# Parameters, a bf16 identity and the causal mask carried in the x load; the mean row of the first residual built by products with partial sums

## The chip, the cores and the metric

One core of one Trainium2 chip runs the whole program. The metric is the device time of one execution in microseconds (us). Before the change the median of three timed runs is 85.83 us (85.80 to 85.87).

## The reference

A small perceiver layer over x of shape (2, 64, 1024), in three residual steps, each over a layer norm without weights. Both batches together are the 128 partitions of the kernel. Cut to what matters here:

```
q1 = fake_quant(layernorm(x));  q2 = fake_quant(ctx)      # to 0..255 and back
x  = x + q1 @ q2                                          # ctx: (2, 1024, 1024)
n  = layernorm(x)                                         # (x - mean) / sqrt(var + eps)
q, k = rope(n @ Wq.T), rope(n @ Wk.T);  v = n @ Wv.T      # 32 heads, 8 key heads
scores = where(causal, q k.T / sqrt(32), -inf)
x  = x + (softmax(scores) @ v) @ Wo.T
x  = x + layernorm(x) @ (qweight * scales).T + bias + 2 * lora
```

## The kernel before, in words

Every engine has its own list of instructions, written out by hand, and semaphores between them; nothing is scheduled by a tool, so the order in the code is the order on the engine. Three stretches matter.

**Front (0 to 13 us).** The sync engine's queue issues all large loads one behind another: x, seven pieces of ctx of 1 MB, the last piece of ctx in two halves, the constants for rotation and mask (L300), wk in two halves, wq[0], the two LoRA matrices, wq[1], wq[2], wv, wq[3], and later Wo and the rest. ScalarE's own queue issues two more at the start: the four quantisation parameters (`par`, L330) and the fp32 identity (`ident`, L331). VectorE takes the statistics of x, normalises and rounds it, and makes a bf16 copy of the identity (L560). TensorE first runs nine products on a constant tile that feed nothing (`keep_warm`, L748), then transposes the rounded x with the bf16 identity (L758).

**The cross product (13 to 26 us).** For each piece of ctx, as it lands, VectorE (and ScalarE for parts of the last two pieces) rounds it to bytes (L566, L362), and TensorE multiplies (L773) into two PSUM banks, `XP[0]` and `XP[1]`.

**The passage to attention (25.5 to 28.6 us).** VectorE forms the new residual `x1` in two halves, each with its row sums (L593). TensorE transposes half 0 (L800), writes the causal mask with an identity product into three of the four score banks (`open_scores`, L816), which the products q k.T later add to, and waits for the mean. VectorE writes the mean over 128 columns (`mean_wide`, L500), and TensorE transposes it (L807), so that every partition has minus the mean of every token in its row. Then VectorE adds that row to the transposed x1 to give `nT` (L505), in pieces of 2, 2 and 4 blocks, and TensorE starts the projections with wk and wq (L811), eight products of 256 columns and eight of 512 ahead of the first transposition back. ScalarE makes the bf16 mask (L372) and copies the transposed x1 out of PSUM (L376). From 28.56 us to the end TensorE works almost without a gap.

The few lines of the passage before, on VectorE and on TensorE:

```
dve.wait_ge(s_x1, 2);  mean_wide[:, :] = (psum0 + psum1) * (-1/E)     # L500, 128x128
dve.wait_ge(s_nt, 2);  nT[k:k+n] = x1T[k:k+n] + MTP                   # L505
transpose_x1(0); pe.wait_ge(s_mb, 1); open_scores(2), (3), (0)
transpose_mean(); transpose_x1(1); open_scores(1)
```

Of the kernel before, what the change touches and what calls it, by code (L numbers as in the profile page):

```python
# [23 lines left out]
HIGH_BYTE = 0x64  # L24
HALF_BASE = 1024.0
# [6 lines left out]
WARM_A, WARM_B, WARM_0 = 9, 3, 2  # L32
# [30 lines left out]
C_ID, C_COS, C_SIN, C_MASK = 0, P, P + DH, P + 2 * DH  # L63
C_ALL = P + 2 * DH + T
# [4 lines left out]
def build(nc, x, ctx_in, ctx_last, params, consts, wk_in, wv_in, wq_in, wo_in, qwT, aT, bT, bias, scales, out):  # L69
    with ExitStack() as es:  # L70
# [25 lines left out]
        par = sb("par", [P, 4], F32)  # L96
        sc = sb("sc", [P, 9], F32)
        z_u8 = sb("z_u8", [P, 1], U8)
        xs = sb("xs", [P, E], F32)
# [10 lines left out]
        identb = sb("identb", [P, P], BF16)  # L110
        maskb = sb("maskb", [P, A * G, T], BF16)
# [4 lines left out]
        mean_wide = sb("mean_wide", [P, P], F32)  # L116
        mean1 = mean_wide[:, 0:1]
# [51 lines left out]
        XP = [bank[2], bank[3]]  # L169
# [13 lines left out]
        s_par, s_cst, s_x = sem("par_loaded"), sem("ident_loaded"), sem("x_loaded")  # L183
        s_tabs = sem("rotary_and_mask_loaded")
# [11 lines left out]
        s_cb = sem("bf16_ident_ready")  # L196
        s_mb = sem("bf16_mask_ready")
# [93 lines left out]
        def _(sp):  # L291
            sp.dma_start(xs[:, :], x).then_inc(s_x, 16)
# [36 lines left out]
        def _(act):  # L329
            act.dma_start(par[:, :], params).then_inc(s_par, 16)  # L330
            act.dma_start(ident, consts[:, C_ID:C_ID + P]).then_inc(s_cst, 16)  # L331
# [18 lines left out]
            nc.scalar.activation(warm[:, :], warm[:, :], ACT.Sqrt).then_inc(s_warm, 1)  # L350
            deviation(0)
# [5 lines left out]
            nc.scalar.activation(q1T[:, :, :], XT[1][0][:, :].bitcast(BF16), ACT.Copy).then_inc(s_q1T, 1)  # L357
            act.wait_ge(s_fill[3], 1)
# [385 lines left out]
        def _(pe):  # L744
# [12 lines left out]
            for k in range(KT):  # L757
                last = nc.tensor.transpose(q1p[:, k * P:(k + 1) * P], q1[:, k * P:(k + 1) * P], identb[:, :])  # L758
# [312 lines left out]
```

## Time and profile before

| | us |
|---|---|
| median of three timed runs | 85.83 |
| the profiled execution, device time | 85.58 |
| its span, first to last instruction | 83.8 |
| TensorE busy | 71.9 |
| VectorE busy | 57.6 |
| ScalarE busy | 31.4 |
| GpSimd busy | 23.2 |

The profiled execution took 85.58 us, of which 83.8 us lie between its first and last instruction; it is 0.25 us under the median of the timed runs. Busy shares are averages: until about 25 us the loads of ctx set the pace, and behind 28.56 us TensorE does. The mean granted TensorE clock is 0.994 of full, and 1.00 in every stretch between 0 and 82 us; the rate at which the products are taken shows which of its two levels the engine is at.

### The profile page before, as it was taken

Reading aid. Unit: us, or ns where it says so; the run is one execution under the profiler, and the core shown is the slowest. Engines: PE = TensorE matmul, PEld = TensorE weight load, DVE = VectorE, ACT = ScalarE, POOL = GpSimd, SP = SyncE. Lnnn points to the kernel's source line nnn. Section 1 sums busy time; section 2 is a strip of 40 time slices with the busy share of each in tenths; the row PEclk is TensorE's granted clock in tenths of the full one; section 3 lists DMA queues with packets and bytes.
Section 4 is the critical chain, followed back from the end, with each engine's and each line's share of the span. In section 5 each row is a group of like instructions: output and inputs, shape, how many; then the busy total and the mean of one; then the engine's idle time right before and its main releaser. Section 6 shows DMA issues by size and latency. Waiting matters only on the chain.

```text
span 83.8 us, 1356 instructions
## 1 busy us (share of the span) xinstructions
PE 71.9 (86%) x530; PEld 43.6 (52%) x532; DVE 57.6 (69%) x117; ACT 31.4 (37%) x56; POOL 23.2 (28%) x17
## 2 busy tenths in 40 slices
PE   0019769998799999999999999799999999999940
PEld 0003152552365686445485557564876649778830
DVE  4488999997568666303608999979993529657870
ACT  2500343000376683001021963879647903460000
POOL 7990029910000002995000000300089800000000
PEclk9999999999999999999999999999999999999997
DMA  3899999999999999999999999991000000000032
GB/s 31 310 405 416 422 438 430 426 419 415 395 411 405 409 427 419 419 415 426 409 415 407 417 413 365 367 365 43 4 0 8 0 0 0 0 0 0 30 135 85
DMA packets 6023, 22.83 MB, mean 272 GB/s; under 512 B 641, under 2 KB 2305, under 8 KB 4481
## 3 DMA queue, kind: packets, MB, share of 16 engines
q1 hardware_dynamic: 5728, 22.68, 68.0%
q10 hardware_dynamic: 288, 0.07, 0.4%
q8 instruction: 4, 0.07, 0.3%
q14 instruction: 3, 0.02, 0.1%
HBM read 22.22 MB, written 0.52 MB: 271 GB/s over the span
## 4 chain that ended last, share of the span: by engine, by line
PE 64%; DMA 23%; SPq 5%; ACT 2%; DVE 2%; issue 1%
PE bank L811 25%; DMA raw<-ctx_last_dram 23%; PE bank L884 17%; PE bank L976 10%; SPq L296 4%; PE bank L842 2%; PE bank L853 2%; PE bank L866 2%; ACT v L406 1%; PE bank L894 1%; PE bank L773 1%; PE bank L816 1%; ACT ctxq L362 1%; PE bank L800 1%; DVE ctxq L715 1%
## 5 line engine op out<-in xcount | busy, mean ns | idle before, releaser
L884 PE MATMUL bank<-raw,turned 128*128 128x512 f32 (+2 forms) x48 | 15.2, 456 | 0.0
L811 PE MATMUL bank<-wq,nT 128*128 128x512 f32 x32 | 14.7, 595 | 0.0
L566 DVE TENSOR_SCALAR ctxq<-raw,sc,par 128x1024 uint8<-128x1024 f32 (+1 forms) x16 | 12.7, 849 | 2.3 <-DMA raw<-ctx_dram 1.5
L748 PE MATMUL bank<-warmb 128*128 128x512 bf16 x13 | 5.9, 609 | 6.1 <-DVE stats L532 5.9
L773 PE MATMUL bank<-ctxq,shift_parts 128*64 128x512 f16 (+1 forms) x72 | 10.4, 373 | 0.8 <-DVE ctxq L566 0.6
L884 PEld LDWEIGHTS bank<-raw,turned 128*128 128x128 f32 x48 | 8.6, 190 | 4.5 <-issue 3.9
L811 PEld LDWEIGHTS bank<-wq,nT 128*128 128x128 f32 x32 | 5.8, 190 | 5.5 <-issue 4.8
L475 POOL CAST qwa<-raw 128x2048 fp32r<-128x2048 int8 x3 | 5.6, 1895 | 7.9 <-DVE ctxq L650 7.9
L458 POOL TENSOR_SCALAR x0r<-xs,rowsum 128x1024 f32<-128x1024 f32 x1 | 5.1, 5130 | 5.5 <-DVE rowsum L579 5.5
L773 PEld LDWEIGHTS bank<-ctxq,shift_parts 128*64 128x64 f16 x72 | 3.7, 113 | 5.7 <-DVE ctxq L566 2.0
L362 ACT ACTIVATE ctxq<-raw,par,sc 128x256 uint8<-128x256 f32 (+1 forms) x5 | 3.0, 641 | 9.6 <-DMA raw<-ctx_dram 9.0
L773 PE MATMUL bank<-ctxq,q1T 128*64 128x512 f16 (+1 forms) x36 | 6.6, 363 | 0.0
L748 PEld LDWEIGHTS bank<-warmb 128*128 128x128 bf16 x14 | 1.7, 135 | 8.6 <-issue 8.6
L460 POOL CAST bF<-bTs 128x1024 fp32r<-128x1024 f32 x1 | 1.0, 1037 | 15.8 <-DMA bTs<-bT_dram 15.8
L287 POOL MEMSET ctxq<- 128x2048 f32 x3 | 5.3, 1807 | 0.0
L635 DVE TENSOR_REDUCE rmax<-bank 128x8 f32<-128x512 f32 x4 | 2.7, 686 | 3.6 <-PE bank L842 3.6
L976 PE MATMUL bank<-qwa,n_hi 128*128 128x288 f32 (+2 forms) x24 | 5.0, 332 | 0.0
L610 DVE TENSOR_TENSOR ctxq<-bank,rot_tab 128x512 f32<-128x512 f32 x2 | 1.4, 692 | 5.0 <-PE bank L811 4.9
L464 POOL TENSOR_TENSOR bF<-bTs,bF 32x1024 fp32r<-32x1024 f32 x2 | 4.8, 2376 | 0.2
L976 PE MATMUL bank<-qwa,n_lo 128*128 128x288 f32 (+2 forms) x24 | 4.6, 326 | 0.0
L811 PE MATMUL bank<-wv,nT 128*128 128x256 f32 x16 | 4.1, 379 | 0.0
L468 POOL CAST qwa<-aTs 128x128 fp32r<-128x128 f32 x1 | 0.3, 296 | 13.5 <-issue 13.5
(117 smaller groups left out, 116.8 us busy)
## 6 DMA issues: line engine op xcount, KB each, us to landing
raw<-ctx_dram SPq DMA_DIRECT2D x7, 1024.0 KB, 12.1
wq<-wq_dram SPq DMA_DIRECT2D x4, 1024.0 KB, 20.9
raw<-wo_dram SPq DMA_DIRECT2D x4, 1024.0 KB, 21.7
raw<-ctx_last_dram SPq DMA_DIRECT2D x2, 512.0 KB, 19.1
wk<-wk_dram SPq DMA_DIRECT2D x2, 512.0 KB, 21.1
wv<-wv_dram SPq DMA_DIRECT2D x1, 1024.0 KB, 19.0
raw<-qwT_dram SPq DMA_DIRECT2D x1, 1024.0 KB, 21.9
xs<-x_dram SPq DMA_DIRECT2D x1, 512.0 KB, 3.8
```

The costliest lines, as they stand in the source:

```text
L287: engine.memset(words, HALF_FILL).then_inc(s_fill[c], 1)
L296: sp.dma_start(raw_v[:, k], ctx_in[k]).then_inc(s_ctx[k], 16)
L362: nc.scalar.activation(ctx_bytes[:, u * E:(u + 1) * E, 0][:, cols], ctx_words(1, k, cols), ACT.Identity, scale=sc[:, 1:2], bias=par[:, Z2: ...
L458: nc.gpsimd.tensor_scalar(x0r[:, :], xs[:, :], rowsum[:, 1:2], 0.0, ALU.add, ALU.add).then_inc(s_x0r, 1)
L464: nc.gpsimd.tensor_tensor(bF[rows, :], bTs[rows, :], bF[rows, :], ALU.subtract).then_inc(s_bF, 1)
L475: nc.gpsimd.tensor_copy(*wide(piece)).then_inc(s_qwf, 1)
L566: nc.vector.tensor_scalar(to[:, cols], ctx_words(b, k, cols), sc[:, 1:2], par[:, Z2:Z2 + 1], ALU.mult, ALU.add).then_inc(s_u8, 1)
L748: nc.tensor.matmul(spare[:, 0:HALF], warmb[:, 0:P], warmb[:, :], start=True, stop=True)
L773: last = nc.tensor.matmul(XP[j][toks, at:at + c1 - c0], lhsT(toks), ctxq[:, at0 + c0:at0 + c1], start=(k == 0 and n == 0), stop=(k == KT - ...
L811: last = nc.tensor.matmul(dst, nT[:, k, :], weight(k), start=(k == 0), stop=(k == KT - 1))
L884: last = nc.tensor.matmul(WOP[j][:, 0:n], cT[:, k, :], wo_row[:, k, row0:row0 + n], start=(k == 0), stop=(k == KT - 1))
L976: last = nc.tensor.matmul(FFP[j][:, 0:width], src[:, k, :], qwa[:, k, first:first + width], start=(n == 0 and k == 0), stop=(n == 1 and k ...
```

## The change

- The load of x becomes one load of rows of 1124 words in place of 1024: x, the four parameters, a bf16 identity (64 words) and the bf16 causal mask (32 words). The two loads on ScalarE's queue are gone, and no copy to bf16 is made on the chip.
- The load of constants holds only the cosine and sine tables (64 words per row, 128 before), and stands behind the two loads of wk.
- The fp32 identity is made on ScalarE from the bf16 one, once, behind its copy of the transposed q1.
- The four products that write the mask into the score banks run ahead of the transposition of q1, in the place of four of the nine `keep_warm` products. The cross product moves to banks 0 and 1, since banks 2 to 5 hold the mask from then on.
- The mean row: TensorE multiplies each half's sums, spread over 128 columns as the stationary operand, by the fp32 identity (`spread_sums`), the first as soon as half 0 is there. VectorE makes the factor -1/E part of the step that forms `nT`, and computes the mean itself for one column only.

```
-WARM_A, WARM_B, WARM_0 = 9, 3, 2
+WARM_A, WARM_B, WARM_0 = 5, 3, 2
-C_ID, C_COS, C_SIN, C_MASK = 0, P, P + DH, P + 2 * DH
-C_ALL = P + 2 * DH + T
+C_ID, C_COS, C_SIN = 0, P, P + DH
+C_ALL = P + 2 * DH
+X_PAR, X_ID, X_MASK = E, E + 4, E + 4 + P // 2
+X_ALL = X_MASK + T // 2
...
-        mean_wide = sb("mean_wide", [P, P], F32)
-        mean1 = mean_wide[:, 0:1]
+        mean1 = mean[:, 1:2]
-        XP = [bank[2], bank[3]]
+        XP = [bank[0], bank[1]]
...
-            sp.dma_start(xs[:, :], x).then_inc(s_x, 16)
+            sp.dma_start(x_row[:, :], x).then_inc(s_x, 16)
...
-            sp.dma_start(cst[:, P:C_ALL], consts[:, P:C_ALL]).then_inc(s_tabs, 16)
             for c in range(2):
                 ks = slice(4 * c, 4 * c + 4)
                 sp.dma_start(wk[:, ks, :], wk_in[:, ks, :]).then_inc(s_wk[c], 16)
+            sp.dma_start(cst[:, P:C_ALL], consts).then_inc(s_tabs, 16)
...
-            act.dma_start(par[:, :], params).then_inc(s_par, 16)
-            act.dma_start(ident, consts[:, C_ID:C_ID + P]).then_inc(s_cst, 16)
...
+            nc.scalar.activation(ident, identb, ACT.Copy).then_inc(s_cst, 1)
...
-            act.wait_ge(s_tabs, 16)
-            nc.scalar.activation(maskb[:, :, :], cst[:, C_MASK:C_MASK + T].unsqueeze(1).to_broadcast([P, A * G, T]),
-                                 ACT.Copy).then_inc(s_mb, 1)
...
-                nc.vector.tensor_scalar(mean_wide[:, :], psum[:, 1, 0:1].to_broadcast([P, P]), psum[:, 1, 1:2], -1.0 / E,
+                nc.vector.tensor_scalar(mean1, psum[:, 1, 0:1], psum[:, 1, 1:2], -1.0 / E,
                                         ALU.add, ALU.mult).then_inc(s_mean, 1)
...
-                    nc.vector.tensor_tensor(nT[:, k:k + n, :], x1T[:, k:k + n, :],
-                                            MTP[:, 0:P].unsqueeze(1).to_broadcast([P, n, P]), ALU.add).then_inc(s_nT, 1)
+                    nc.vector.scalar_tensor_tensor(out=nT[:, k:k + n, :], in0=MTP[:, 0:P].unsqueeze(1).to_broadcast([P, n, P]),
+                                                   scalar=-1.0 / E, in1=x1T[:, k:k + n, :], op0=ALU.mult,
+                                                   op1=ALU.add).then_inc(s_nT, 1)
...
-            dve.wait_ge(s_cst, 16)
-            nc.vector.tensor_copy(identb[:, :], ident).then_inc(s_cb, 1)
...
-            pe.wait_ge(s_cb, 1)
+            pe.wait_ge(s_x, 16)
+            for r in range(R):
+                nc.tensor.matmul(SCO[r][:, :], identb, mask.unsqueeze(1).to_broadcast([P, A * G, T]),
+                                 start=True, stop=False, skip_group_check=True)
             pe.wait_ge(s_q1, 1)
...
+            def spread_sums(j):
+
+                last = nc.tensor.matmul(MTP[:, 0:P], psum[:, 1, j:j + 1].to_broadcast([P, P]), ident,
+                                        start=(j == 0), stop=(j == 1))
+                if j == 1:
+                    last.then_inc(s_nt, 1)
...
             transpose_x1(0)
-            pe.wait_ge(s_mb, 1)
-            for r in (2, 3, 0):
-                open_scores(r)
-            transpose_mean()
+            spread_sums(0)
+            pe.wait_ge(s_x1, 2)
+            spread_sums(1)
             transpose_x1(1)
-            open_scores(1)
```

TensorE's list in the passage, before the change: the transpositions of the two halves of x1 (`x`, L800), the mask products (L816), the mean (L807), and the first projection.

```order
L800 MATMUL bank<-cst,x 128x128 x4
L816 MATMUL bank<-maskb,identb 128x512 x3
L807 MATMUL bank<-cst,mean_wide 128x128
L800 MATMUL bank<-cst,x 128x128 x4
L816 MATMUL bank<-maskb,identb 128x512
L811 MATMUL bank<-wk,nT 128x256 x8
```

The same place after the change, where `psum` are the row sums of the two halves:

```order
L798 MATMUL bank<-cst,x 128x128 x4
L804 MATMUL bank<-cst,psum 128x128 x2
L798 MATMUL bank<-cst,x 128x128 x4
L811 MATMUL bank<-wk,nT 128x256 x8
```

All four mask products have left the passage, and the transposed mean has become two products with the sums.

The sync engine's queue from its start to wq[1], as a difference (`x_row` is the row with x, parameters, identity and mask; `cst` the constants):

```order
-L292 DMA xs<-x_dram 128x1024
+L292 DMA x_row<-x_dram 128x1124
 L296 DMA raw<-ctx_dram 128x2048 x7
 L299 DMA raw<-ctx_last_dram 128x1024 x2
-L300 DMA cst<-consts_dram 128x128
-L303 DMA wk<-wk_dram 128x1024 x2
+L302 DMA wk<-wk_dram 128x1024 x2
+L303 DMA cst<-consts_dram 128x64
 L308 DMA wq<-wq_dram 128x2048
```

The row of x is 100 words longer, and the constants are half as long and have moved behind wk; from wq[0] on the queue is the same.

## Rows read from the trace of the kernel before

**Rows 1.** The chain that ended last, merged: start, duration, what
```profile
5.24 19.52 DMA raw<-ctx_last_dram
...
25.53 0.92 PE bank L773 x12
...
27.04 0.65 PE bank L816 x3
27.69 0.29 PE bank L807
...
28.56 10.56 PE bank L811 x32
```

**Rows 2.** Timeline of the passage: start, duration, engine, line, operation, idle before
```profile
27.08 0.60 ACT L376 ACTIVATE turned<-bank 128x512 f32<-128x512 f32 x1 [0.68 <-PE bank L800]
27.17 0.08 DVE L593 DVE_READ_ACCUMULATOR x<-bank,sc,x0r 128x1 f32 x1
27.29 0.29 DVE L500 TENSOR_SCALAR mean_wide<-psum 128x128 f32<-128x128 f32 x1
27.63 0.33 PE L807 MATMUL bank<-cst,mean_wide 128*128 128x128 f32 x1
27.80 0.60 PE L800 MATMUL bank<-cst,x 128*128 128x128 f32 x4
28.00 0.76 DVE L505 TENSOR_TENSOR nT<-turned,bank 128x256 f32<-128x256 f32 x2 [0.42 <-PE bank L807]
29.06 0.69 DVE L505 TENSOR_TENSOR nT<-turned,bank 128x512 f32<-128x512 f32 x1 [0.31 <-ACT turned L376]
```

**Rows 3.** The same view, TensorE's weight loads around the arrival of wq[1]
```profile
34.67 0.19 PEld L811 LDWEIGHTS bank<-wq,nT 128*128 128x128 f32 x1 [0.24 <-issue]
35.38 0.33 PEld L811 LDWEIGHTS bank<-wq,nT 128*128 128x128 f32 x2 [0.52 <-DMA wq<-wq_dram]
35.96 0.19 PEld L811 LDWEIGHTS bank<-wq,nT 128*128 128x128 f32 x1 [0.24 <-issue]
```

**Rows 4.** DMA queues from 2 to 8 us: packets, MB, share of 16 engines
```profile
q1 hardware_dynamic: 349, 2.14, 87.6%
q10 hardware_dynamic: 288, 0.07, 5.2%
```

**Rows 5.** The same view from 8 to 20 us
```profile
q1 hardware_dynamic: 704, 5.11, 101.2%
```

**Rows 6.** Groups by line and shape: count, busy us, mean ns, idle before
```profile
L505 DVE TENSOR_TENSOR nT<-turned,bank 128x256 f32<-128x256 f32 x2 | 0.8, 418 | 0.4 <-PE bank L807 0.4
L715 DVE SCALAR_TENSOR_TENSOR ctxq<-bank,rs,raw 128x256 f32<-128x256 f32 x2 | 1.0, 484 | 0.4 <-PE bank L976 0.4
L560 DVE CAST identb<-cst 128x128 bf16<-128x128 f32 x1 | 0.2, 220 | 0.0
```

**Rows 7.** Timeline where VectorE first waits for ctx, and ScalarE's first share
```profile
19.70 1.54 DVE L566 TENSOR_SCALAR ctxq<-raw,sc,par 128x1024 uint8<-128x1024 f32 x2 [0.56 <-DMA raw<-ctx_dram]
22.25 0.82 ACT L362 ACTIVATE ctxq<-raw,par,sc 128x512 uint8<-128x512 f32 x1 [8.97 <-DMA raw<-ctx_dram]
```

**Rows 8.** The constant products of L748: duration ns min/median/max, first and last start
```profile
L748 PE MATMUL bank<-warmb x13: 379/631/634, 5.9 to 22.9; 128*128 128x512 bf16 x13
```

**Rows 9.** Timeline of TensorE where its rate rises, and at a later pause
```profile
12.01 1.49 PE L748 MATMUL bank<-warmb 128*128 128x512 bf16 x3
14.63 0.38 PE L773 MATMUL bank<-ctxq,shift_parts 128*64 128x512 f16 x2
52.29 0.66 PE L831 MATMUL bank<-cst,ctxq 128*128 128x128 f32 x4
53.41 0.67 PE L866 MATMUL bank<-ctxq,v 64*32 64x128 f32 x32 [0.46 <-ACT v L406]
```

**Rows 10.** Group of the output projection's products behind that pause: count, busy, mean ns
```profile
L884 PE MATMUL bank<-raw,turned 128*128 128x512 f32 x16 | 7.3, 599 | 0.0
```

**Rows 11.** The same view, the first projections' products
```profile
L811 PE MATMUL bank<-wq,nT 128*128 128x512 f32 x32 | 14.7, 595 | 0.0
```

More of the change, by code:

```diff
@@ L24 @@
 HIGH_BYTE = 0x64
+BF16_ONE = 0x3F80
 HALF_BASE = 1024.0
@@ L59, in unit, with build @@
     return k * B + b
-C_ID, C_COS, C_SIN, C_MASK = 0, P, P + DH, P + 2 * DH
-C_ALL = P + 2 * DH + T
+C_ID, C_COS, C_SIN = 0, P, P + DH
+C_ALL = P + 2 * DH
+X_PAR, X_ID, X_MASK = E, E + 4, E + 4 + P // 2
+X_ALL = X_MASK + T // 2
 S1, S2, Z1, Z2 = range(4)
-def build(nc, x, ctx_in, ctx_last, params, consts, wk_in, wv_in, wq_in, wo_in, qwT, aT, bT, bias, scales, out):
+def build(nc, x, ctx_in, ctx_last, consts, wk_in, wv_in, wq_in, wo_in, qwT, aT, bT, bias, scales, out):
     with ExitStack() as es:
@@ L95, in build @@
         cst = sb("cst", [P, C_ALL], F32)
-        par = sb("par", [P, 4], F32)
         sc = sb("sc", [P, 9], F32)
         z_u8 = sb("z_u8", [P, 1], U8)
-        xs = sb("xs", [P, E], F32)
+        x_row = sb("x_row", [P, X_ALL], F32)
+        xs, par = x_row[:, 0:E], x_row[:, X_PAR:X_ID]
+        identb, mask = x_row[:, X_ID:X_MASK].bitcast(BF16), x_row[:, X_MASK:X_ALL].bitcast(BF16)
         x0r = sb("x0r", [P, E], F32)
@@ L180, in build @@
         LUP = [bank[6], bank[2]]
-        s_par, s_cst, s_x = sem("par_loaded"), sem("ident_loaded"), sem("x_loaded")
-        s_tabs = sem("rotary_and_mask_loaded")
+        s_cst, s_x = sem("ident_ready"), sem("x_params_ident_and_mask_loaded")
+        s_tabs = sem("rotary_loaded")
         s_ctx = [sem(f"ctx{c}_loaded") for c in range(KT - 1 + len(LAST_PIECES))]
@@ L350, in _ @@
             nc.scalar.activation(warm[:, :], warm[:, :], ACT.Sqrt).then_inc(s_warm, 1)
+            act.wait_ge(s_x, 16)
             deviation(0)
@@ L536, in _ @@
             nc.vector.tensor_scalar(rs[:, 0, 0:1], mv[:, 1:2], EPS, None, ALU.add).then_inc(s_var, 1)
-            dve.wait_ge(s_par, 16)
             nc.vector.reciprocal(sc[:, 0:2], par[:, S1:S2 + 1])
@@ L757, in _ @@
             for k in range(KT):
-                last = nc.tensor.transpose(q1p[:, k * P:(k + 1) * P], q1[:, k * P:(k + 1) * P], identb[:, :])
+                last = nc.tensor.transpose(q1p[:, k * P:(k + 1) * P], q1[:, k * P:(k + 1) * P], identb)
             last.then_inc(s_q1t, 1)
@@ L793, in _ @@
                 last.then_inc(s_xp, 1)
-            pe.wait_ge(s_cst, 16)
+            pe.wait_ge(s_cst, 1)
             def transpose_x1(j):
@@ L802, in transpose_x1 @@
                 last.then_inc(s_nt, 1)
-            def transpose_mean():
-                pe.wait_ge(s_mean, 1)
-                nc.tensor.transpose(MTP[:, 0:P], mean_wide[:, :], ident).then_inc(s_nt, 1)
+            def spread_sums(j):
[3 more added lines that the diff above has]
+                    last.then_inc(s_nt, 1)
             def project(dst, weight, k0, k1):
@@ L812, in project @@
                 return last
-            def open_scores(r):
-                nc.tensor.matmul(SCO[r][:, :], identb[:, :], maskb[:, :, :].rearrange("p i t -> p (i t)"),
-                                 start=True, stop=False, skip_group_check=True)
             def queries(a, k0, k1):
@@ L1032 @@
     mask = _np.where(_np.tril(_np.ones((T, T), bool)), f(0), f(-1e30)).astype(f)
-    consts = _np.concatenate([_np.eye(P, dtype=f)] + [_np.tile(t, (B, 1)) for t in (cos, sin, mask)], 1)
+    consts = _np.concatenate([_np.tile(t, (B, 1)) for t in (cos, sin)], 1)
+    mask = (_np.tile(mask, (B, 1)).view(_np.uint32) >> 16).astype(_np.uint16).view(f)
+    ident = (_np.eye(P, dtype=_np.uint16) * _np.uint16(BF16_ONE)).view(f)
     def rows(n):
@@ L1046 @@
     arrays = {
-        "x": rows("x").reshape(P, E),
+        "x": _np.concatenate([rows("x").reshape(P, E), params, ident, mask], 1),
         "ctx": by_k[0:KT - 1],
         "ctx_last": _np.concatenate([by_k[KT - 1][:, :, cols].reshape(P, -1) for cols in LAST_PIECES], 1),
-        "params": params,
         "consts": consts,
```

4 lines of the change are left out of this document (removed).

## The prediction

> **What bounds the kernel now.** I read the chain of waits first. It has one transfer, the last half of ctx, which ends at 24.76 us; then some 3.7 us in which the engines hand on to each other; then TensorE from 28.56 us on, with one piece of 10.56 us for the 32 records of wk and wq [rows 1]. So a change can pay in three places: when ctx lands, in the passage, and behind 28.56 us.
>
> The timeline of the passage says what ended last there. The sums of the second half of x1 are there at 27.25 us (27.17 + 0.08). VectorE's wide mean runs from 27.29 to 27.58, TensorE's transposition of it from 27.63 to 27.96, VectorE's first nT starts at 28.00, and the first projection at 28.56 [rows 1, 2]. The three mask products end at 27.69 (27.04 + 0.65), and these ends are modelled with what is still in the array, so TensorE could take the mean at 27.63. The chain names them, but they lie in the wait for the mean: cover, not cost.
>
> Third, the weight loads of the projection. Record follows record at 0.43 us there (a product has two, each with its load), and a load usually starts one record ahead after 0.24 us of idle. At 35.38 us the load waited 0.52 us, and for the transfer of wq[1]. It came 0.28 us later than usual, but its record was due only at 35.53 (0.43 before the load at 35.96), so almost nothing was lost: the transfer is just in time [rows 3]. **This row decides here.** If everything ahead of it comes earlier and wq[1] does not, TensorE waits at this place for the whole difference.
>
> **The transfers.** The 16 DMA engines work without a pause from 3 us to past 50 us: 101.2% busy between 8 and 20 us, with 5.11 MB, which is 0.421 MB per us of engine time (5.11 / 12.14) [rows 5]. So what leaves the front of the queue brings all behind it forward.
> - Removed: ScalarE's queue (q10), 288 packets and 0.07 MB, 5.2% of 6 us = 0.312 us of the 16 engines [rows 4]. By bytes alone (66 KB) it would be 0.16 us.
> - Added: 400 bytes in each of 128 rows of x, 51 KB / 0.421 = 0.122 us [rows 5].
> - Constants: 33 KB fewer, 0.078 us at the same rate. They stand ahead of wq[1] before and after, behind ctx in both.
> - ctx lands 0.312 - 0.122 = 0.19 us earlier; lower end by bytes (16 KB) 0.04 us, upper end 0.31 if the longer rows cost nothing.
> - wq[1] lands 0.312 - 0.122 + 0.078 = 0.27 us earlier; lower end by bytes (49 KB) 0.12 us, upper end 0.39. I take 0.19 and 0.27, since the engine time of just those packets is a row, and is the nearest there is.
>
> The Trainium skill (DMA: Bandwidth & Descriptors, How a descriptor splits into AXI transactions) speaks against the long row: it says that a descriptor which does not start at a multiple of 256 bytes spends beats on bytes that nobody uses, and rows of 4496 bytes mostly start off such a multiple. As an estimate from that page: up to 149 beats a row against 128, so up to 0.20 us more for x in place of 0.122, which would leave 0.19 us for wq[1]. No row here shows such a transfer.
>
> **The front.** x may land a little later, having 10% more bytes, or a little earlier, having no second queue beside it. I put it at nothing: VectorE later waits 0.56 us for ctx [rows 7], and gains 0.22 us more there as the copy of the identity goes [rows 6]. With ctx 0.19 us earlier this covers a delay of x up to 0.56 + 0.22 - 0.19 = 0.59 us, and beyond that each tenth costs a tenth. The new copy of the identity on ScalarE, bounded by 0.2 us (the same shape on VectorE, [rows 6]) and 0.6 us (L376, four times as wide, [rows 2]), falls into its 8.97 us of idle [rows 7]: nothing, and TensorE wants the fp32 identity only at 26.4 us. Four mask products take the place of four constant ones of the same columns: nothing either. The wait on the load of x in front of them is over by then, since the statistics of x come behind it. The move of the cross product to banks 0 and 1 gives no new wait, as the copy of q1 out of bank 0 was waited for already.
>
> **The passage.** Counted from the sums at 27.25 us:
> - Gone: VectorE's step between sums and TensorE, that is 27.58 - 27.25 = 0.33 us. What is left of it, the one-column mean, runs beside TensorE.
> - Added: an fp32 product in place of a transposition. A product of 512 columns is two records of 0.43 us each (one weight load apart, [rows 3]), so one of 128 columns should be two of 0.107 us, where a transposition shows one; the isolated transposition took 0.33 [rows 2], so the product takes some 0.44 us. Ends: 0.33 (no second pass) and 0.66 us (two passes with nothing overlapped).
> - Added: a three-operand step for nT, 484 ns against 418 ns for the same shape [rows 6]: 0.07 us. The ends are 0 and 0.07 per step; the second and third pieces end at 28.76 and 29.75 [rows 2], and their first products stand two and four times 0.43 us behind 28.56, at 29.4 and 30.3; this slack of over 0.5 us takes a longer step too.
> - A floor: ScalarE's copy of half 0 ends at 27.68 [rows 2], so nT can't start before 27.72.
> - Spreading the first sums lies in TensorE's wait for half 1: nothing. The two removed groups of mask products lay in waits too: nothing.
> - Sum: nT starts at 27.25 + 0.05 + 0.44 + 0.04 = 27.78 in place of 28.00, so 0.22 us earlier, less 0.07 for its own length: 0.15 us. Ends: 0.28 less 0.07 = 0.21 at the floor; with 0.66 us nT starts at 28.00 as before, and it loses 0.07.
>
> **The sum.** TensorE is ready for its projections 0.19 + 0.15 = 0.34 us earlier, and reaches wq[1] so much earlier; wq[1] is there 0.27 us earlier. The later one counts: 0.27 us. The 0.07 us left over turn into a wait at the first product of wq[1]. Behind it no load ended a wait in the profile, and everything is TensorE and its partners, who shift along. The profiled execution would go from 85.58 us (span 83.8, and 1.78 around it, which I leave alone) to 85.31; against the median of the timed runs, 85.83, that is 85.56 us.
>
> **The rivals.**
> - *The small packets filled gaps.* Engines show over 100% busy, so records overlap, and q10 may have cost only its bytes. Then ctx gains 0.04 and wq[1] 0.12: min(0.19, 0.12) = 0.12 us, 85.71 us. For it: a total above 100% [rows 5]. Against it: while q10 ran, q1 moved 2.14 MB in 6 us [rows 4], some of that the start-up. The unaligned rows of x push the same way.
> - *The spread takes the place of the mean.* With 0.66 us and 0.07 lost the passage gains nothing, and only ctx's 0.19 - 0.07 = 0.12 us come through: 85.71 us; with ctx by bytes too it is no gain at all, 85.86.
> - *wq[1] is not the bound.* If the long rows cost little, it lands up to 0.39 earlier, and TensorE's full 0.34 us come through: 85.49 us.
> - *The clock falls in the passage (slower).* The constant products took 0.631 us at the start and 0.379 at the upper level [rows 8]: 512 columns in 0.43 us (the records start so far apart) are 1.2 GHz, in 0.21 us 2.4 GHz. The engine was at the lower level at 12.01, when work became dense, and at the upper by 14.63 us [rows 9]. The change takes four mask products out of the passage, 0.85 us at 0.21; between 26.4 and 28.4 us eight transpositions and two short products are left. Should the engine fall to 1.2 GHz there and need as long again to rise, 2.6 us of the projections run at half the rate, 1.3 us lost: 85.56 + 1.3 = 86.9 us. It decides from the moment at which wk's records stand 0.43 us apart. Against it: between 52.29 and 53.41 us only four transpositions ran, with 0.46 us idle [rows 9], and the products of 512 columns behind them took 599 ns against 595 ahead of them [rows 10, 11]. The Trainium skill (TensorE: Matmul & The Clock Gate, Part 4: PE-mode transpose) says that transpositions don't count as work for the clock, which would make this rival likelier. The stretch at 52 us neither confirms nor refutes that; it shows that so short a stretch without other work did no harm.
>
> **How the numbers follow.** Forecast, 85.56 us, with its neighbour of the full 0.34: 0.58. Small packets free: 0.20. The spread eats the gain: 0.12. The clock, or x so late that the front shows: 0.10. About 0.2% (0.17 us) is what a measurement of this kernel tells from no change, so 85.66 and 86.00 are the borders. Faster gets nearly all of the 0.58, and none of the two at 85.71: 0.56. Same gets both of those and a rest: 0.34. Slower 0.10. The range goes from the upper ends of the transfer (85.83 - 0.39 = 85.44, and 0.06 for what I did not see) to the case without any gain: 85.38 to 85.88.
>
> **What would show it.** The load of wq[1] should be waited for still, with some 0.1 us more idle than usual and a pause in TensorE's products, and end near 35.1 us. ctx_last should end its wait at 24.57. Between the sums of half 1 and the first nT I expect 0.53 us in place of 0.75. nT's first piece should show 0.48 us. Wrong would be: ctx landing as before (the packets were free), a first projection less than 0.1 us earlier relative to the sums, a wait for wq[1] that is gone, or products of wk at half the rate.

## The result, and the profile after

The changed kernel takes 85.29 us (median of 4 runs, 85.19 to 85.41), the one before beside it 85.81 us: a ratio of 0.9942, 95% interval 0.9924 to 0.996. It is 0.5 us faster (0.34 to 0.65). The forecast was 0.27 us, 85.56: the direction was right, the size was half of what came, and 85.29 lies under the range. Times compared are of runs in the usual, faster state; two runs in all (87.36 and 86.22 us, of two of the experiments) were in a slower one and don't count.

| us | before | after |
|---|---|---|
| profiled execution, device time | 85.58 | 85.41 |
| its span | 83.8 | 83.6 |
| TensorE, VectorE busy | 71.9, 57.6 | 70.5, 56.8 |
| x, last half of ctx first used | 4.52, 24.78 | 4.11, 24.34 |
| first projection | 28.56 | 27.96 |

The profiled execution of after is 0.12 us above its median, and that of before 0.23 us under its own, so two thirds of the gain don't show between these two profiles.

The timeline of the passage after the change (columns as in [rows 2]), answering to [rows 2, 7]:

```profile
4.11 1.29 DVE L530 BATCH_NORM_STATS2 stats<-x_row 128x6 f32<-128x512 f32 x2 [1.08 <-DMA x_row<-x_dram]
...
19.29 1.54 DVE L561 TENSOR_SCALAR ctxq<-raw,sc,x_row 128x1024 uint8<-128x1024 f32 x2 [0.70 <-DMA raw<-ctx_dram]
...
24.34 1.09 ACT L362 ACTIVATE ctxq<-raw,x_row,sc 128x256 uint8<-128x256 f32 x2 [0.17 <-DMA raw<-ctx_last_dram]
...
26.73 0.08 DVE L588 DVE_READ_ACCUMULATOR x<-bank,sc,x0r 128x1 f32 x1
26.84 0.21 DVE L497 TENSOR_SCALAR mean<-psum 128x1 f32<-128x1 f32 x1
26.86 0.30 PEld L804 LDWEIGHTS bank<-cst,psum 128*128 128x128 f32 x2 [0.20 <-DVE x L588]
27.39 0.76 DVE L502 SCALAR_TENSOR_TENSOR nT<-bank,turned 128x256 f32<-128x256 f32 x2 [0.33 <-PE bank L804]
27.96 1.32 PE L811 MATMUL bank<-wk,nT 128*128 128x256 f32 x5 [0.17 <-DVE nT L502]
```

All loads up to here are early: VectorE's wait for ctx ends at 19.29 in place of 19.70 [rows 7], and the last half is used at 24.34, 0.44 us earlier. From the sums (26.81) to nT it takes 0.58 us in place of 0.75 [rows 2]. TensorE begins its projections 0.60 us earlier. Then wq[1] comes, in the timeline of TensorE's weight loads, answering to [rows 3]:

```profile
34.10 0.19 PEld L811 LDWEIGHTS bank<-wq,nT 128*128 128x128 f32 x1 [0.24 <-issue]
35.33 0.30 PEld L811 LDWEIGHTS bank<-wq,nT 128*128 128x128 f32 x2 [1.04 <-DMA wq<-wq_dram]
35.86 0.19 PEld L811 LDWEIGHTS bank<-wq,nT 128*128 128x128 f32 x1 [0.24 <-issue]
```

By the usual 0.43 us a record, the third load counted from the one that waited (the 35.86 one) was due at 34.10 + 3 x 0.43 = 35.39; before, it stood at 35.96 [rows 3]. So 0.57 us were gained ahead of this place, and 0.47 of them are given back here. The chain of waits says it too (start, duration, what): the last transfer on it is no longer ctx [rows 1] but wq[1].

```profile
16.24 19.04 DMA wq<-wq_dram
35.28 0.04 issue
35.33 3.70 PE bank L811 x8
```

**A yardstick.** This third load, counted from the one that waited, stands 49.51 to 49.62 us ahead of the device time in all thirteen profiles in which the load of wq[1] shows a wait for its transfer (85.58 - 35.96 = 49.62, 85.41 - 35.86 = 49.55). Nothing behind it was changed by the loads or the passage. When it is late, the kernel is late.

What makes it late can be told as well. Where the wait for wq[1] costs nothing, this load stands 7.39 to 7.41 us behind the first projection (before: 35.96 - 28.56 = 7.40). After the change it stands 35.86 - 27.96 = 7.90 behind it: 0.5 us of waiting.

Two views of the transfers explain both sides. The stretches named, with busy time of each engine (count), clock, DMA share and GB/s; of before:

```profile
2.00:2.60 0.60, 0.00 (x0) 0.00 (x0) 0.60 (x1) 0.60 (x1) 0.60 (x1) 1.00 0.13 34
24.00:26.00 2.00, 1.85 (x28) 1.16 (x26) 1.07 (x3) 1.78 (x5) 0.00 (x0) 1.00 1.05 407
```

and of after:

```profile
2.00:2.60 0.60, 0.00 (x0) 0.00 (x0) 0.60 (x1) 0.21 (x2) 0.60 (x1) 1.00 0.84 292
24.00:26.00 2.00, 1.89 (x29) 1.17 (x25) 1.31 (x3) 1.26 (x3) 0.00 (x0) 1.00 0.95 305
```

Before, the DMA engines stand almost still between 2.0 and 2.6 us, after they don't. And between 24 and 26 us, where wk is being loaded, the new kernel moves only 305 GB/s with busy engines: 0.20 MB less than before, 0.48 us at 0.421 MB/us [rows 5]. The queue's own lines, from 0 to 8 us (packets, MB, share), of before and then of after:

```profile
q1 hardware_dynamic: 365, 2.20, 74.7%
```

```profile
q1 hardware_dynamic: 393, 2.48, 80.2%
```

0.28 MB more by 8 us is 0.67 us of transfers; 0.05 MB of it is the longer rows of x. The front gained more than twice what was forecast (0.44 us for 0.19), and the stretch at 24 us took most of it back before wq[1].

### The profile page after: what moved, and what is told of

It reads as the page before. It is cut to its first block, busy times and chain, and to the rows that moved or that the text cites. A ratio compares the mean times of both kernels' runs of the same rounds, so it can differ in the third digit from the quotient of the medians.

```text
span 83.6 us, 1353 instructions
## 1 busy us (share of the span) xinstructions
PE 70.5 (84%) x531; PEld 42.8 (51%) x531; DVE 56.8 (68%) x116; ACT 31.1 (37%) x56; POOL 23.2 (28%) x17
## 4 chain that ended last, share of the span: by engine, by line
PE 53%; DMA 23%; SPq 18%; issue 1%; ACT 1%; DVE 1%
DMA wq<-wq_dram 23%; PE bank L878 17%; PE bank L811 17%; PE bank L968 10%; SPq L296 4%; SPq L311 3%; SPq L308 3%; SPq L310 3%; SPq L303 3%; PE bank L836 2%; PE bank L847 2%; SPq L302 2%; PE bank L860 2%; SPq L299 1%; ACT v L403 1%
## 5 line engine op out<-in xcount | busy, mean ns | idle before, releaser
L561 DVE TENSOR_SCALAR ctxq<-raw,sc,x_row 128x1024 uint8<-128x1024 f32 (+1 forms) x16 | 12.7, 850 | 2.4 <-DMA raw<-ctx_dram 1.7
L743 PE MATMUL bank<-warmb 128*128 128x512 bf16 x10 | 3.7, 501 | 5.5 <-DVE stats L530 5.5
L362 ACT ACTIVATE ctxq<-raw,x_row,sc 128x256 uint8<-128x256 f32 (+1 forms) x5 | 3.0, 640 | 9.8 <-DMA raw<-ctx_dram 9.3
L455 POOL TENSOR_SCALAR x0r<-x_row,rowsum 128x1024 f32<-128x1024 f32 x1 | 5.1, 5127 | 5.0 <-DVE rowsum L574 5.0
L743 PEld LDWEIGHTS bank<-warmb 128*128 128x128 bf16 x10 | 0.9, 114 | 6.9 <-issue 6.8
```

Of the source, the lines that this page charges most:

```text
L362: nc.scalar.activation(ctx_bytes[:, u * E:(u + 1) * E, 0][:, cols], ctx_words(1, k, cols), ACT.Identity, scale=sc[:, 1:2], bias=par[:, Z2: ...
L455: nc.gpsimd.tensor_scalar(x0r[:, :], xs[:, :], rowsum[:, 1:2], 0.0, ALU.add, ALU.add).then_inc(s_x0r, 1)
L561: nc.vector.tensor_scalar(to[:, cols], ctx_words(b, k, cols), sc[:, 1:2], par[:, Z2:Z2 + 1], ALU.mult, ALU.add).then_inc(s_u8, 1)
L743: nc.tensor.matmul(spare[:, 0:HALF], warmb[:, 0:P], warmb[:, :], start=True, stop=True)
```

## The experiments

Diffs are against the changed kernel unless said. "x", "ctx" and "wq[1]" are the times at which x, the last half of ctx and wq[1] are first used. `...` marks lines left out. The medians come from several series of runs, in which the kernel before lies between 85.72 and 85.81 us; the ratios are each taken to the kernel before of the same series.

**Loads alone.** The new loads with TensorE's and VectorE's old passage:

```
-WARM_A, WARM_B, WARM_0 = 5, 3, 2
+WARM_A, WARM_B, WARM_0 = 9, 3, 2
...
-        XP = [bank[0], bank[1]]
+        XP = [bank[2], bank[3]]
...
-            spread_sums(0)
-            pe.wait_ge(s_x1, 2)
-            spread_sums(1)
+            for r in (2, 3, 0):
+                open_scores(r)
+            transpose_mean()
             transpose_x1(1)
+            open_scores(1)
```

> The changed kernel with its loads (one row of x, parameters, identity and mask; nothing on ScalarE's queue) but with the passage of the kernel before (mask products between the transpositions, wide mean on VectorE, transposed). Theory A, the loads carry the gain because the transfers start without a pause: x is used at about 4.1 us, the last half of ctx ends its wait near 24.35 us, the first projection starts near 28.15, and the time is 0.40 to 0.45 us under before (about 85.38). Theory B, the packets' engine time only, as predicted: ctx 0.19 us earlier, about 85.6. Theory C, the gain comes from the passage: as before, 85.8.

85.25 us, ratio 0.9939 (0.9927 to 0.9951): all of the gain without the new passage. ctx is at 24.22, the first projection at 28.00, and TensorE waits for wq[1], though less long than after, since it arrives later:

```profile
35.19 0.30 PEld L811 LDWEIGHTS bank<-wq,nT 128*128 128x128 f32 x2 [0.90 <-DMA wq<-wq_dram]
```

**Sums alone.** The kernel before (the diff is against it), with the sums spread by products, the factor in the step for nT, and the mask products still in the passage:

```
...
             transpose_x1(0)
+            spread_sums(0)
             pe.wait_ge(s_mb, 1)
             for r in (2, 3, 0):
                 open_scores(r)
-            transpose_mean()
+            pe.wait_ge(s_x1, 2)
+            spread_sums(1)
             transpose_x1(1)
```

> The kernel before with its own loads; only the mean row is made by products with the sums and the factor moved into the step that forms nT; the mask products stay between. Theory A: the first nT starts 0.1 to 0.2 us earlier than 28.00, but wq[1] still lands at 35.35, so the time stays within 0.05 us of before (85.8). Theory C, the passage carries the gain: 0.15 us or more faster.

85.88 us, ratio 1.0011 (1.0002 to 1.0019). The expectation of an earlier nT missed; the timeline of this kernel's passage shows why:

```profile
27.32 0.08 DVE L593 DVE_READ_ACCUMULATOR x<-bank,sc,x0r 128x1 f32 x1
27.70 0.41 PEld L806 LDWEIGHTS bank<-cst,psum 128*128 128x128 f32 x2
28.33 0.76 DVE L504 SCALAR_TENSOR_TENSOR nT<-bank,turned 128x256 f32<-128x256 f32 x2 [0.68 <-PE bank L806]
```

0.93 us from sums (27.40) to nT, 0.18 more than before. The second spread's weights start only 0.30 us after the sums, behind the mask products; with these gone it is 0.05 us (26.86 after 26.81). In the old order VectorE's mean ran while TensorE was at the mask products. So in these two orders the products with the sums pay only where the mask products have left the passage.

**Small loads back.** Two loads on ScalarE's queue at the start, with the old shapes, that nothing uses: 128 x 16 B and 128 x 512 B; then each of them alone.

```
...
+            act.dma_start(spare[:, 0:4], par_in).then_inc(s_spare, 16)
+            act.dma_start(spare[:, 4:4 + P], idn_in).then_inc(s_spare, 16)
...
```

> The changed kernel, with two loads added on ScalarE's queue at the start (128 rows of 16 bytes and 128 rows of 512 bytes) into a tile that nothing reads. Theory A: the first queue shows a pause without packets between 2.0 and 2.4 us as before, x is used at 4.5 us in place of 4.1, and the time goes up by 0.4 to 0.5 us, to 85.7 to 85.8. Theory B: x lands as in the changed kernel, all behind it 0.31 us later (engine time of 288 packets), 85.6, and no pause. If the two loads are nothing: 85.3.

> The changed kernel with only the 128 rows of 16 bytes added on ScalarE's queue at the start, into a tile that nothing reads. With both small loads the first queue had moved 2.28 MB by 8 us, against 2.48 without. Theory A, a second queue at the start holds the first one up whatever it carries: 2.35 MB or less by 8 us, x used 0.2 us later, time up by 0.2 us, 85.5. Theory B, only engine time counts: 144 of 288 packets, the short ones, 0.1 us or less, 85.35.

> The changed kernel with only the 128 rows of 512 bytes added on ScalarE's queue at the start. Theory A: as with the parameters, 0.2 us or more up, and the start of the first queue is slowed alike. Theory B: 0.16 us by its bytes to 0.2 us by its packets, 85.45 to 85.5, and the start (bytes of the first queue by 3 us) stays as in the changed kernel, 0.39 MB.

| | after | both | 16 B rows | 512 B rows | before, again |
|---|---|---|---|---|---|
| median, us | 85.29 | 85.60 | 85.50 | 85.40 | 85.75 (one run) |
| ratio to before | 0.9942 | 0.9982 | 0.9973 | 0.9965 | |
| 95% interval | .9924-.996 | .9973-.999 | .9964-.9983 | .9954-.9976 | |
| GB/s, 2.0 to 2.6 us | 292 | 188 | 218 | 41 | 130 |
| MB of q1 by 8 us | 2.48 | 2.28 | 2.38 | 2.28 | 2.16 |
| x | 4.11 | 4.36 | 4.41 | 4.73 | 4.41 |
| ctx | 24.34 | 24.71 | 24.45 | 24.65 | 24.98 |
| wq[1] | 35.33 | 35.47 | 35.48 | 35.19 | 35.55 |

By the medians both together cost 0.31 us, the 16-byte rows 0.21 and the 512-byte rows 0.11; by the ratios 0.34, 0.27 and 0.20. The first is by chance the 0.312 that stood in the sum, but engine time isn't what is paid. From 2 to 8 us, the 16-byte rows alone:

```profile
q1 hardware_dynamic: 366, 2.31, 97.1%
q10 hardware_dynamic: 144, 0.00, 1.3%
```

They take 1.3% of 6 us, 0.08 us, and cost 0.21 us or more. With them the first queue has moved 0.10 MB less by 8 us, where they are 2 KB: a load on a second queue at the very start holds back the first. This rests on the bytes by 8 us (2.38 MB; 2.43 to 2.51 in eleven profiles of kernels with the new loads and nothing on a second queue or in front of ctx) and on x (4.41; 4.06 to 4.27 in those). The rate between 2.0 and 2.6 us doesn't tell by itself: 218 GB/s lies among their 180 to 292. Why the first queue is held back stays open.

**Small loads on the first queue, behind x.** The same two with `sp` in place of `act`.

> The changed kernel with both small loads on the sync engine's own queue, right behind x. Theory A, the second queue is what holds x up: x is used at 4.1 us as in the changed kernel, and only the 66 KB and their packets come between x and ctx, so 0.16 to 0.31 us up, 85.45 to 85.6, less than with both on ScalarE's queue (85.60) if the pause at the start costs anything of its own. Theory B: engine time alone, the same 85.6 as with both on ScalarE's queue.

86.22 us, ratio 1.0069 (1.0046 to 1.0093): the expectation of 85.45 to 85.6 missed by 0.6 us or more. The runs of this kernel scatter widely (85.96 to 86.84), and the profile is of the slowest of these. The sync engine's own timeline, and the stretch behind it:

```profile
1.18 0.42 SPq L295 DMA_DIRECT2D spare<-par_dram  x1
1.64 0.42 SPq L296 DMA_DIRECT2D spare<-idn_dram  x1
2.11 4.24 SPq L300 DMA_DIRECT2D raw<-ctx_dram  x7
```

```profile
3.50:4.50 1.00, 0.00 (x0) 0.00 (x0) 0.37 (x1) 0.00 (x0) 1.00 (x1) 1.00 0.89 244
```

Each load takes about 0.47 us to issue, whatever its size, so ctx is issued 0.94 us later (2.11 for 1.17), and the engines fall to 244 GB/s where after has 386. The median is 0.93 us above after. The Trainium skill (DMA: Bandwidth & Descriptors, Issuing engines are not separate DMA queues) says that issuing on several engines saves only the time of the issue. Here that time is 0.94 us, and the same two loads are 0.62 us (0.75 by the ratios) cheaper on ScalarE's queue than on this one: no more than the issue, so these runs agree.

**Constants ahead of wk**, as before, in their new half size:

```
+            sp.dma_start(cst[:, P:C_ALL], consts).then_inc(s_tabs, 16)
             for c in range(2): ... wk
-            sp.dma_start(cst[:, P:C_ALL], consts).then_inc(s_tabs, 16)
```

> The changed kernel with the constants (128 rows of 256 bytes) issued ahead of wk, as in the kernel before, and not behind it. All four profiles with the constants behind wk show the transfers at 200 to 290 GB/s for about 1.2 us as wk starts (24 to 25.5 us), and the two with the constants ahead of wk show none. Theory A, it is the order of the queue: the dip is gone, wq[1] lands 0.4 us earlier than 35.3, the wait for it goes, and the time is 0.1 to 0.2 us under the changed kernel (about 85.15). Theory B, it is where wk lies in memory, which is as in the changed kernel here: the dip stays, and the time is 85.3.

85.18 us, ratio 0.9941 (0.993 to 0.9953). The ratio is that of after. The transfers run at 333 GB/s from 24 to 26 us: the slow stretch stays, so the place of the small rows isn't its cause. In this profile ctx is late (24.66), the first projection starts at 28.28, and the third load stands at 35.67, 7.39 behind it: here wq[1] costs nothing.

**wk first in memory.** The changed kernel with wk as the first tensor; its instructions are the same.

```
-def build(nc, x, ctx_in, ctx_last, consts, wk_in, ...
+def build(nc, wk_in, x, ctx_in, ctx_last, consts, ...
```

> The changed kernel with wk made the first tensor in memory in place of the fifth; all instructions and their order stay. Theory F, the slow packets of wk (240 to 300 ns for 4 KB in place of 160) come from where wk lies: the dip at 24 to 25.5 us goes or moves, wq[1] lands 0.3 us earlier, 85.1 us. Theory G, they come from the order and time of the transfers: the dip stays at that time, 85.3 us.

85.30 us, ratio 0.9941 (0.9928 to 0.9955). The same time, but another picture in the stretches:

```profile
22.00:22.50 0.50, 0.50 (x6) 0.11 (x2) 0.50 (x2) 0.50 (x1) 0.00 (x0) 1.00 0.70 197
...
24.50:25.00 0.50, 0.50 (x10) 0.25 (x6) 0.33 (x1) 0.34 (x2) 0.00 (x0) 1.00 1.01 418
```

24.5 to 25 us has 418 GB/s where after has 213, and 22 to 22.5 us has 197 where after has 393. The slow stretch has moved 2 us forward, from wk to the last piece of ctx. So it can move with the places of the tensors, but they alone don't decide: the four kernels with small loads put back have one order of tensors among them, and with the 512-byte rows it is nearly absent (385 GB/s from 24 to 26 us), with the 16-byte rows or both it isn't (293 and 297). With the small loads behind x it comes from 24.5 us on as well, though everything is late by then, and hits the last half of ctx:

```profile
25.00:25.50 0.50, 0.50 (x8) 0.23 (x4) 0.18 (x1) 0.50 (x2) 0.00 (x0) 1.00 0.90 246
```

In the three profiles with the old loads (before, before again, sums alone) it is absent. Each of these is one profile of one execution. What the stretch is stays open.

**LoRA matrices behind wq[3]**, 576 KB out of wq[1]'s way:

```
-                if c == 0:
+                if c == 3:
                     sp.dma_start(aTs[:, :, :], ...
                     sp.dma_start(bTs[:, :], bT).then_inc(s_bT, 16)
```

> The changed kernel with the two LoRA loads (576 KB) issued behind wq[3] in place of between wq[0] and wq[1]. wq[1] then lands about 1.4 us earlier and TensorE never waits for it. If the wait for wq[1] takes 0.1 us or so of the passage's gain in a usual execution, the time is 0.1 us under the changed kernel (85.2); if the wait that the profile of the changed kernel shows (1.04 us idle of the loads, from a slow stretch of the transfers at 24 to 25.5 us) is the usual case, 0.3 us under it (85.0). If TensorE has another bound there: no difference.

85.99 us, ratio 1.0022 (1.0013 to 1.0031). The wait for wq[1] is gone as expected, yet the kernel is 0.7 us slower than after, where 85.0 to 85.3 us was expected. In its chain of waits there is now a run of VectorE with one swollen step, and GpSimd's timeline shows what ran beside it:

```profile
45.68 0.69 DVE ctxq L632
46.37 0.60 DVE rsum L639
...
47.23 2.08 DVE ctxq L645
49.31 0.05 issue
49.36 0.66 PE bank L847 x4
```

```profile
42.84 1.04 POOL L457 CAST bF<-bTs 128x1024 fp32r<-128x1024 f32 x1 [26.15 <-DMA bTs<-bT_dram]
43.97 4.79 POOL L461 TENSOR_TENSOR bF<-bTs,bF 32x1024 fp32r<-32x1024 f32 x2
```

L645 took 2.08 us; its next call, with GpSimd done, 0.69. It ended about 0.6 us behind GpSimd's last subtraction (43.97 + 4.79 = 48.76). The Trainium skill (SBUF — State Buffer, SBUF: two separate sides) says that a VectorE step with two inputs in SBUF and a GpSimd step that reads SBUF exclude each other for a whole instruction. This trace agrees: the step looks like a wait to about 48.6 us and then its usual 0.69, while L632, which has one input in PSUM, kept its 0.69 beside the same GpSimd work. The next experiment shows it by leaving the subtraction out: all four calls of the step then take 0.69 us.

**The passage without any wait for wq.** To see whether the passage counts when no load covers it, both LoRA matrices stand behind wq[3], and GpSimd's subtractions, which give the low part of LoRA B, are left out, so these kernels don't compute the whole result; once with the new passage, once with the old. Both were run a second time.

```
...
-            for q in (1, 3):
-                rows = slice(q * P // 4, (q + 1) * P // 4)
-                nc.gpsimd.tensor_tensor(bF[rows, :], bTs[rows, :], bF[rows, :], ALU.subtract).then_inc(s_bF, 1)
```

> The changed kernel with both LoRA loads behind wq[3] and without GpSimd's subtraction that makes the low part of the LoRA B matrix (4.8 us of GpSimd; this part of the computation is left out). With the subtraction in place it had run beside VectorE's softmax and stretched one of its steps from 0.69 to 2.08 us, which is why the LoRA loads behind wq cost 0.7 us. Theory D: the wait for wq[1] is what takes the passage's gain. Then, with wq[1] early and VectorE undisturbed, TensorE goes from 27.95 us on without a wait, and the time is 0.15 to 0.25 us under the changed kernel: 85.05 to 85.15. Rival: TensorE has another bound behind wq[1] (wq[2], wv or wo, each now later by 1.4 us), and it stays at 85.3 or above.

> The same, with the passage of the kernel before (wide mean, transposed; mask products between; both passages differ in nothing else). Theory D: now nothing hides it, and it is 0.15 to 0.18 us slower than its partner (the first nT starts 0.75 us after the sums in one, 0.58 in the other). Rival, the passage is worth nothing wherever wq[1] lands: equal within 0.05 us, as the two were with the LoRA loads in their usual place (85.29 and 85.25).

> The kernel of early wq[1] and new passage again (LoRA loads behind wq[3], GpSimd's subtraction for the low part of LoRA B left out), beside its partner. Theory D: 0.15 us or more under its partner, as the steps of the passage say. Rival, the passage is worth nothing in the total: equal within 0.08 us or slower, as the first pair was (85.01 and 84.90); then it has to lose its 0.17 us somewhere between ctx's landing and the first projection, or ctx has to land later with it.

> The partner with the passage of the kernel before. Theory D: 85.05 or more where the other is 84.9. Rival: 84.9, as before. In both, no load of TensorE waits for a transfer behind 28 us, and the time from the sums of half 1 to the first projection is 1.32 us here and 1.15 in the other.

| | new | old | new again | old again |
|---|---|---|---|---|
| median, us | 85.01 | 84.90 | 84.84 | 85.04 |
| 95% of ratio | .9896-.9922 | .9892-.9918 | .9872-.9902 | .9899-.9927 |
| ctx | 24.72 | 24.16 | 24.26 | 24.45 |
| first projection | 28.34 | 27.94 | 27.88 | 28.23 |
| between them | 3.62 | 3.78 | 3.62 | 3.78 |
| the profiled execution | 85.29 | 84.85 | 84.81 | 85.18 |
| less the first projection | 56.95 | 56.91 | 56.93 | 56.95 |

The timeline of the first with the new passage, then of the first with the old:

```profile
27.11 0.08 DVE L583 DVE_READ_ACCUMULATOR x<-bank,sc,x0r 128x1 f32 x1
27.77 0.76 DVE L497 SCALAR_TENSOR_TENSOR nT<-bank,turned 128x256 f32<-128x256 f32 x2 [0.33 <-PE bank L799]
```

```profile
26.55 0.08 DVE L583 DVE_READ_ACCUMULATOR x<-bank,sc,x0r 128x1 f32 x1
27.38 0.75 DVE L498 TENSOR_TENSOR nT<-turned,bank 128x256 f32<-128x256 f32 x2 [0.42 <-PE bank L797]
```

The passage is 0.16 us shorter, and not only in these four: from the last half of ctx to the first projection it is 3.61 to 3.62 us in all eleven profiles with the new passage, and 3.78 in all six with the old. And the last row of the table shows that it comes through: from the first projection to the device time it is 56.91 to 56.95 us with either passage. The medians alone don't show it, +0.11 in the first pair and -0.20 in the second, since ctx lands anywhere from 24.16 to 24.72 in kernels with the same loads ahead of it, which is more than the effect. The profiles give no sign that the new passage itself makes ctx late (24.72 and 24.26 with it, 24.16 and 24.45 without).

**Constants ahead of wk, LoRA A alone behind wq[3].** LoRA B stays where it was, so GpSimd's work does too. With the new passage, and with the old:

```
...
-                if c == 0:
+                if c == 3:
                     sp.dma_start(aTs[:, :, :], ...
+                if c == 0:
                     sp.dma_start(bTs[:, :], bT).then_inc(s_bT, 16)
```

> The changed kernel with the constants ahead of wk, and with only the small LoRA load (64 KB, wanted at 52 us) behind wq[3]. wq[1] and the large LoRA load land 0.15 us earlier, GpSimd's work stays where VectorE is idle. Theory D: TensorE still waits for wq[1], so all of it comes through: 0.15 us under the changed kernel with the constants ahead of wk (85.18), about 85.03 to 85.1. If wq[1] isn't the bound: 85.2 to 85.3.

> The fastest kernel so far (constants ahead of wk, small LoRA load behind wq[3], 84.98 us) with the passage of the kernel before. Theory D, the wait for wq[1] hides the passage: equal within 0.08 us, and the load of wq[1] waits some 0.4 us in place of 0.58. Rival, the passage counts here: 0.15 us slower.

84.98 us, ratio 0.9919 (0.9904 to 0.9933), and 84.97 us, ratio 0.9912 (0.9896 to 0.9927). Both are 0.8 to 0.9% faster than the kernel before and 0.3 us under the changed one. The load of wq[1] still waits, with the new passage and then with the old:

```profile
27.88 3.69 PE L812 MATMUL bank<-wk,nT 128*128 128x256 f32 x16 [0.17 <-DVE nT L503]
34.75 0.30 PEld L812 LDWEIGHTS bank<-wq,nT 128*128 128x128 f32 x2 [0.58 <-DMA wq<-wq_dram]
35.29 0.19 PEld L812 LDWEIGHTS bank<-wq,nT 128*128 128x128 f32 x1 [0.24 <-issue]
```

```profile
34.74 0.42 PEld L812 LDWEIGHTS bank<-wq,nT 128*128 128x128 f32 x2 [0.44 <-DMA wq<-wq_dram]
35.40 0.19 PEld L812 LDWEIGHTS bank<-wq,nT 128*128 128x128 f32 x1 [0.24 <-issue]
```

But these waits cost nothing: the third load stands 35.29 - 27.88 = 7.41 and 35.40 - 28.00 = 7.40 us behind the first projection, as in the kernel before, and the last transfer in the chain of waits is ctx again in both. So the expectation that the wait for wq[1] hides the passage is not what these profiles show: the new passage reaches its first projection 0.12 us earlier (with ctx 0.04 later), and its profiled execution is 0.13 us shorter (84.83 and 84.96). The equal medians don't contradict that; the runs of the two cover 84.83 to 85.30 and 84.94 to 85.21.

**The kernel before, once more,** to see how usual the execution is on which the forecast rests:

> The kernel before once more, for its profile. The profile that the prediction was worked out from is of an execution of 85.58 us, 0.25 under the median. Theory E: that execution was quick because ctx landed early in it. In a usual one (85.8) the last half of ctx ends its wait at 24.95 or later, the first projection starts at 28.75 or later, and wq[1] (landing at 35.3 to 35.5) is there before TensorE wants it, with no wait. Rival: the usual execution looks the same up to wq[1], and loses its 0.2 us later or outside the span.

85.75 us. ctx is used at 24.98 and not 24.78, TensorE starts at 28.76 and not 28.56, and wq[1]:

```profile
35.55 0.36 PEld L811 LDWEIGHTS bank<-wq,nT 128*128 128x128 f32 x2 [0.50 <-DMA wq<-wq_dram]
36.15 0.19 PEld L811 LDWEIGHTS bank<-wq,nT 128*128 128x128 f32 x1 [0.24 <-issue]
```

The load is again just in time: expected was that it wouldn't be waited for. The execution of [rows 1 to 3] was 0.2 us early in its loads.

## Why the prediction was right in sign and wrong in size

**What bounds the kernel: right.** wq[1] was named from one row [rows 3] as the place where a gain would stop, and it is: with the new loads, old and new passage give the same time (85.25 and 85.29), because the third load stands 7.72 us behind the first projection with the old and 7.90 with the new, where 7.40 costs nothing. The load's idle grew from 0.52 to 1.04 us; 0.52 + 0.07 was forecast. It isn't a bound to the hundredth: the third load stood 0.58 us behind the first before and stands 0.53 behind it now, so 0.05 us more came through than wq[1] itself gained. Nor is it always the bound: where ctx lands late (24.66 with the constants first), or with LoRA A moved, it costs nothing.

**The transfers: the step that failed.** "Removed: ScalarE's queue ... 0.312 us", less 0.122 for the longer rows, gave ctx 0.19 and, with 0.078 for the constants, wq[1] 0.27 earlier. The front in fact came about 0.5 us earlier: the last half of ctx is used at 24.78 to 24.98 in the three profiles with the old loads (mean 24.90), and at 24.16 to 24.72 (mean 24.38) in the eleven with the new ones and no small load put back. Between the two profiles of before and after it is 0.44. For wq[1], the yardstick's third load came 0.10 earlier between those two profiles and 0.29 against the repeated one; between medians it must have moved by the whole 0.52, less at most 0.1 for the yardstick's spread. Two terms of that sum were wrong:
- *Removing the queue* was priced by the time its packets occupy. The 16-byte rows cost 0.21 us or more for 0.08 us of engine time. What is paid is the start of the first queue. The total for both (0.31, or 0.34 by the ratios) came out as forecast, but that is luck and not the forecast's mechanism.
- *The rest of the new loads* was priced at a loss of 0.122 - 0.078 = 0.04 us. This is the term that made the size wrong. With both small loads back the kernel should be slower than before; it is faster, ratio 0.9982 (0.9973 to 0.999), so 0.09 to 0.23 us are gained by what is left, and the first queue has moved 2.28 MB by 8 us against 2.16 to 2.20 before, more than the 0.05 MB of longer rows. Were the longer rows free, the constants' 0.078 would remain, just under the low end. Longer rows of x cost nothing that can be seen; why they go with an earlier start was not tried, and which part of the change brings the rest stays open.

Together, some 0.34 us for the queue and 0.15 for the rest make the 0.5 us. The forecast was also counted down from an execution that was itself early: 85.58, ctx at 24.78. Its difference to the profile of after is only 0.17 us; against the repeated profile it is 0.34.

**The slow stretch: not foreseen.** Some 0.2 MB is lost from 24 to 26 us, which at the usual rate is 0.48 us, about what the wait for wq[1] costs in the profile of after. It isn't in the trace of before, so no row could tell of it; only the range could.

**The unaligned rows.** The estimate of up to 0.20 us for x, by the page, would have left less than what was measured: x is used 0.41 us earlier, and ctx 0.44. With the small loads back, so that the second queue is there in both, x is used at 4.36 us with the long rows and at 4.38 to 4.52 with the old ones. Nothing of such a loss shows, though no run changed the rows alone.

**The front: right.** x isn't late, and the copy of the identity is covered.

**The passage: right, and worth nothing in the changed kernel.** 0.15 us was forecast, 0.16 measured (3.62 us against 3.78, in seventeen profiles). The late wq[1] swallows it in the changed kernel; where wq[1] isn't late it comes through. Its parts were off and cancel: nT starts 0.58 us after the sums where 0.53 was expected, and the three-operand step takes 420 ns, as the two-operand one did (418, [rows 6]), where 484 was taken from a step that reads another tile.

**The rivals.** Small packets that filled gaps: refuted, putting them back costs 0.31 us. The spread takes the place of the mean: false after the change, true if the mask products stay (0.93 us). wq[1] not the bound: refuted for the changed kernel by the pair of passages with its loads, but true of the faster kernel with LoRA A moved. The clock: didn't fall. The groups by line and shape of after, for the products with wk and for those of the same shape later, with wv:

```profile
L811 PE MATMUL bank<-wk,nT 128*128 128x256 f32 x16 | 3.7, 384 | 0.2 <-DVE nT L502 0.2
L811 PE MATMUL bank<-wv,nT 128*128 128x256 f32 x16 | 4.1, 379 | 0.0
```

384 ns right behind the passage, 379 in full flow: the engine stayed at the upper of its two levels, 2.4 GHz. By the rule that transpositions don't count as work for the clock (the Trainium skill, TensorE: Matmul & The Clock Gate, Part 4: PE-mode transpose) this passage, with two short products left in it, was the place for a fall to 1.2 GHz; the 384 ns show that there was none. The granted clock of 1.00 in the rows doesn't settle it, for it also reads 1.00 where the constant products took 0.631 us before the rise [rows 8, 9].

## What to carry to other kernels

When a row shows a load "just in time", every gain ahead of it is capped by that load, so ask first what moves it: in the changed kernel 0.16 us of shorter passage was worth nothing. Whether a wait costs anything is not told by its length (0.58 us cost nothing, 1.04 us cost 0.5), but by how far behind the start of its stretch the next work stands, compared with a profile in which nothing waits. Carry small loads of the start inside a large one, and price those that stay by the start of the queue that they delay, not by the time that their packets take. Before forecasting 0.3%, look at how far two executions of the same kernel differ at the place from which the time is counted.

## What the runs showed of the hardware that was not expected

- 2 KB in 16-byte rows on a second queue at the start: 0.21 us or more, for 1.3% of 6 us of engine time.
- Two small loads in front of the large ones in the same queue: 0.93 us, each about 0.47 us of issue.
- A stretch of about 2 us in which busy engines move 300 in place of 400 GB/s, and which stood 2 us earlier in the one run with a tensor placed elsewhere in memory; cause open.
- A VectorE step with two inputs in SBUF, usually 0.69 us, took 2.08 us beside GpSimd's subtraction, and 0.69 again with the subtraction left out.
- ctx landed up to 0.56 us apart (24.16 and 24.72) in kernels that issue the same loads ahead of it.
- The granted clock reads 1.00 also where the products run at the lower of TensorE's two levels; only their rate tells.
